# Attention over 1601 keys, 32 batches on one core: the products with V of a batch's last two key tiles move behind the next batch's first scores

## The edit

The call of `products` for tiles 11 and 12 leaves the end of a batch's step. It stands now in the next batch's step, right behind the scores of its tile 0 and ahead of the key side of slot 0. The last batch's pair follows after the loop. No instruction is added or taken away.

```diff
                         if q is None and t >= KT - 4:
                             turn_w_fc(t - (KT - 4))
                         scores(b, t)
+                        if t == 0 and prev is not None:
+                            for before in (KT - 2, KT - 1):
+                                products(prev, before)
                         uses = SLOTS[t] if q is not None else []
                         first = (len(uses) + 1) // 2
                         for n in uses[:first]:
@@
                             spread_totals(prev, ring[3])
                         for n in uses[first:]:
                             key_use(q, r, n)
-                    for before in (KT - 2, KT - 1):
-                        products(b, before)
-
                 for n in range(len(NUMBERED)):
                     key_use(fixed(0), fixed(1), n)
                 for i in range(2):
@@
                 step(fixed(NB - 3), fixed(NB - 2), fixed(NB - 1), None)
                 step(fixed(NB - 2), fixed(NB - 1), None, None)
+                for before in (KT - 2, KT - 1):
+                    products(fixed(NB - 1), before)
                 spread_totals(fixed(NB - 1), sc[0])
```

## The program it belongs to

```python
def _L0_xattn_ref(Q, K, V, W_Q, b_Q, W_K, b_K, W_V, b_V, W_O, b_O):
    q = _split_heads(Q @ W_Q + b_Q)
    k = _split_heads(K @ W_K + b_K)
    v = _split_heads(V @ W_V + b_V)
    scores = jnp.einsum('bhqd,bhkd->bhqk', q, k) * inv_sqrt_dk
    weights = jax.nn.softmax(scores, axis=-1)
    out = jnp.einsum('bhqk,bhkd->bhqd', weights, v)
    B, _, S, _ = out.shape
    combined = out.transpose(0, 2, 1, 3).reshape(B, S, D_MODEL)
    return combined @ W_O + b_O
...
x = x + _L0_xattn_ref(_layernorm(x, axis=-1), ctx_1024, ctx_1024, ...)
x = x + _L0_attn_ref(_layernorm(x, axis=-1), ...)
x = x + _L0_ffn_ref(_layernorm(x, axis=-1), ...)
```

## The kernel as it stood

| | |
|---|---|
| time, median of 3 (lowest, highest) | 1643.61 us (1643.29, 1645.2) |
| profiled execution, its own time | 1642.6 us |
| its span in the trace | 1640.8 us |
| granted TensorE clock, mean | 0.98 |
| TensorE matmul busy | 1545.2 us (94%) |
| TensorE weight load busy | 1146.0 us (70%) |
| VectorE busy | 1047.4 us (64%) |
| ScalarE busy | 964.9 us (59%) |
| GpSimd busy | 282.1 us (17%) |

### Profiler output for the unedited kernel

One profiled execution on the slowest core, in us unless ns is written; L12 is line 12 of the kernel. 1 busy time (PEld: TensorE's weight loads), 2 busy tenths in 40 slices (PEclk: granted clock), 3 DMA queues, 4 the chain that ended last, 5 costly groups with the idle time before them and its releaser, 6 DMA issues. The chain is left out here.

```text
span 1640.8 us, 54137 instructions
## 1 busy us (share of the span) xinstructions
PE 1545.2 (94%) x23612; PEld 1146.0 (70%) x23612; DVE 1047.4 (64%) x2140; ACT 964.9 (59%) x1713; POOL 282.1 (17%) x229
## 2 busy tenths in 40 slices
PE   5989999999999999999999999999997489999997
PEld 3557777776767777777776777777775378888886
DVE  5476666666666666666666666666667656666651
ACT  3456666666666666666666666666653345545442
POOL 4441111122211111112221111111100101111100
PEclk9989999999999999999999999999998789999998
DMA  6434444444444444444544444444331200000000
GB/s 204 141 112 120 117 115 120 113 109 141 108 105 105 118 117 115 118 112 112 137 113 105 105 115 116 116 118 118 70 88 37 77 1 7 7 7 7 7 7 13
DMA packets 84251, 150.70 MB, mean 92 GB/s; under 512 B 41744, under 2 KB 50208, under 8 KB 84016
## 3 DMA queue, kind: packets, MB, share of 16 engines
q1 hardware_dynamic: 82896, 146.65, 33.8%
q10 hardware_dynamic: 1120, 0.59, 0.1%
HBM read 64.29 MB, written 4.19 MB: 42 GB/s over the span
## 5 line engine op out<-in xcount | busy, mean ns | idle before, releaser
L782 DVE TENSOR_REDUCE mx<-ring 128x1 f32<-128x512 f32 x768 | 487.3, 683 | 229.8 <-PE ring L928 229.4
L735 ACT ACTIVATE PR<-sc 128x512 f32<-128x512 f32 (+1 forms) x832 | 451.1, 598 | 96.6 <-PE sc L956 92.5
L672 POOL TENSOR_TENSOR cTl<-ctx_w,cTh 128x1024 f16<-128x1024 f32 x120 | 198.8, 1656 | 872.5 <-ACT cTh L698 861.1
L956 PEld LDWEIGHTS sc<-QS,KS 128*128 128x128 f16 (+1 forms) x3328 | 217.7, 99 | 60.8 <-issue 2.3
L956 PE MATMUL sc<-QS,KS 128*128 128x128 f16 (+1 forms) x3328 | 256.1, 220 | 1.8 <-ACT PR L735 0.9
L972 PE MATMUL out_ps<-PR,V 128*32 128x64 f32 x13312 | 252.6, 222 | 4.6 <-issue 1.8
L193 DVE SCALAR_TENSOR_TENSOR Kl<-ring,bk_c,Kh 128x512 f16<-128x512 f32 x240 | 152.1, 634 | 159.5 <-ACT Kh L188 159.5
L928 PE MATMUL ring<-KS,QS 96*128 96x512 f16 x768 | 251.3, 383 | 2.7 <-DVE mx L782 2.7
L972 PEld LDWEIGHTS out_ps<-PR,V 128*32 128x32 f32 x13312 | 205.9, 110 | 64.9 <-ACT PR L735 34.6
L200 ACT COPY V<-ring 128x512 f32<-128x512 f32 (+1 forms) x217 | 120.4, 555 | 192.3 <-PE ring L181 192.3
L188 ACT ACTIVATE Kh<-ring,bk_c 128x512 f16<-128x512 f32 x240 | 143.0, 596 | 149.0 <-PE ring L166 143.7
(11 more groups left out here) (186 smaller groups left out, 1681.2 us busy)
## 6 DMA issues: line engine op xcount, KB each, us to landing
ctx_w<-in_ctx_T SPq DMA_DIRECT2D x32, 1601.0 KB, 7.6
KS<-Kh SPq DMA_DIRECT2D x512, 100.1 KB, 2.2
KS<-Kl SPq DMA_DIRECT2D x256, 100.1 KB, 2.2
QS<-q_rows SPq DMA_DIRECT2D x192, 16.0 KB, 1.9
xN<-in_x SPq DMA_DIRECT2D x4, 512.0 KB, 10.6
out_dram<-res SPq DMA_DIRECT2D x8, 256.0 KB, 2.1
q_rows<-qh SPq DMA_DIRECT2D x2, 512.0 KB, 2.6
q_rows<-ql SPq DMA_DIRECT2D x2, 512.0 KB, 3.1
```

The costliest lines, as they stand in the source:

```text
L672: pool.tensor_tensor(cTl[n % 2][:, :, w], ctxT[n % 2][:, :, w], cTh[n % 2][:, :, w], ALU.subtract).then_inc(ctx_split, 1)
L735: act.activation(PR[p_buf(b, t)][0:m, 512 * (j % 2):512 * (j % 2) + 512], sc[j % SC][0:m, :], ACT.Exp).then_inc(exped, 1)
L782: dve.tensor_reduce(mx[:, p, g:g + 1], bank[:, :], AX.X, ALU.max).then_inc(out_ring["B"], 1)
L956: last = pe.matmul(sc[j % SC][0:r, P * i:P * i + P], KS[b.par][:, p, P * t:P * t + r], QS[b.n % 3][:, p, :], start=True, stop=True)
```

## Measured

Run time went up by 1.2%.

| | before | after |
|---|---|---|
| time, median | 1643.45 us | 1659.77 us (1658.77 to 1664.67) |
| ratio to before | | 1.0115, 95% interval 1.0091 to 1.014 |
| span of the profiled execution | 1640.8 us | 1657.0 us |
| TensorE matmul busy | 1545.2 us | 1542.9 us |
| granted TensorE clock, mean | 0.98 | 0.981 |

The change makes the kernel 16.3 us slower by the two medians (the one before is now of four executions, 1643.45 us). Their quotient is 1.0099; the recorded ratio, 1.0115, is worked out in another way and can differ from the quotient of medians by up to 0.2%, here and in the experiments. TensorE is busy for as long as before (2.3 us less) and its clock is the same, so the added time is time in which it stands still.

The account below looks back on a forecast made before the run. TensorE, working in order, was taken to bound the attention: 0.41 us of waits removed and about 1.0 us added make 0.60 us a boundary, 31 x 0.60 = 18.6 us, so 1643.6 + 18.6 = 1662.2 us, range 1657 to 1667.

Parts of the forecast that it names:

- TensorE bounds the attention: At a batch's end, TensorE's waits count: its later instructions move 0.60 us at each of 31 boundaries, 18.6 us.
- The scores of the next batch's tile 0, moved to the front, wait for the last exponentials: At a batch boundary, halves 0 and 1 wait for tile 12's exponentials on their banks: about 1.0 us of new waits.
- The moved products lose their own waits: Tile 12's products no longer wait 0.20 and 0.21 us for exponentials: 0.41 us removed per boundary.
- 64 products in one run take 1.19 us: Behind the next scores, the products of tiles 11 and 12 run unbroken at 18.5 ns each, 1.19 us.
- A score half takes 0.23 us: Half 1 of the next batch's tile 0 starts at about 683.37 and takes 0.23 us, ending the scores at 683.60.
- The later `select` on VectorE is not awaited: After the moved products, `select` shifts too, but nothing awaits it for some microseconds.
- the rival: Experiments' theory: products end about 1.0 us later, so waiting work, above all VectorE's `select`, is late; no chance given.
- The strongest way to the other side: Tile 0's scores find their banks free: 31 x 0.41 = 12.7 us gained, 1630.9 us; faster by over 0.2%: chance 0.03.

## Afterwards

### Why the prediction was right, and where its terms were off

The prediction said 1662 us (1657 to 1667); the kernel took 1659.77 us. Moved to the front, the next batch's first scores had to wait 0.90 us for the exponentials that read their banks, and ready work stood behind them. That mechanism was forecast; three sizes were off, and the errors of the two that enter the sum partly cancelled. Step by step:

1. **TensorE bounds the attention, and what it waits for at a batch's end comes back in the time.** Right. A batch took 37.35 us before and 37.90 us after, 0.55 us more, and the time rose by 16.3 us over 31 boundaries.
2. **The scores of the next batch's tile 0, moved to the front, wait for the last exponentials of the batch before, because they write the same two score banks.** Right, and this is the main cause of the slowdown. In the trace after, TensorE ran out of key-side work, waited 0.72 us for ScalarE before the first score half, and a further 0.18 us between the halves, 0.90 us where about 1.0 was forecast. The moved products of tile 11, whose data had been ready, stood behind in the queue. With the order of the change kept and the three score banks used in turn across batches, so that the first half found its bank free and the second waited for the exponentials of the last half but one, the kernel took 1643.43 us beside 1642.03 us for the one before, a ratio of 1.0012 (0.9997 to 1.0027) instead of 1.0115, and a batch 37.43 us instead of 37.90. Used in turn in the kernel before, the banks changed nothing (1643.42 us, ratio 1.0004). The Trainium skill, TensorE: Matmul & The Clock Gate, section "The mechanism", says that matmuls stay in strict order, and only weight loads are pulled ahead; the trace agrees: the products came at 691.36 us, behind the waiting scores, though half of them waited for nothing.
3. **The moved products lose their own waits, 0.41 us a boundary.** They did lose them, but they were worth more. The waits of the products' weight loads for exponentials fell from 34.6 us to 22.1 us in total, 12.5 us or 0.40 us for each of 31. The 64 products as a whole, though, took 683.73 - 682.19 = 1.54 us before and 1.03 us after, 0.51 us less. That is still less than what the scores lost, because before the change tile 11's products filled the first 0.49 us of the time in which the last exponentials ran.
4. **64 products in one run take 1.19 us.** Too long: they took 692.39 - 691.36 = 1.03 us. The rate of 18.5 ns had been read from 55 products whose block began interleaved with transposes; a block of 64 alone takes 16.1 ns each. That the transposes made the difference was not tested.
5. **A score half takes 0.23 us.** Too short for the one ahead of the products: its weights started to load at 691.02 us and those of the products at 691.35 us, 0.33 us. The two errors, 0.16 us too much and 0.10 us too little, leave 0.54 us a boundary where 0.60 us was forecast, and that is the difference of 2 us in the time. That they had opposite signs was luck.
6. **The later `select` on VectorE is not awaited.** Right for the boundaries in the steady stretch: VectorE, which frees the products' buffer for the next batch by `select`, waited 35.0 us for the later products, in 31 waits, but the first products of the next batch come microseconds later. As the cause of the slowdown, a later end of the products was the rival, and it fell: with the order of the change and the banks used in turn they still ended 0.5 us later than before, and the kernel took no more than 1.0027 of the time, where half of the loss would have been 1.005. Only at the last boundary, where no key side stands between, did TensorE wait for it, once 0.90 us:

```profile
1257.34 0.65 PE L972 MATMUL out_ps<-PR,V 128*32 128x64 f32 x32 [0.90 <-DVE o_sel L822]
```

The strongest way to the other side had been that the banks are free after all, for a gain of 12.7 us. In this kernel they are not, but using them in turn across batches makes the first half's free. With both tiles' products moved that gained nothing (1643.43 us): the second half still waited 0.41 us. With the banks used in turn and only the last tile's products moved, so that tile 11's products fill the time before the scores, the kernel got faster, 1636.21 us, ratio 0.9954 (0.994 to 0.9969). The same split with the banks as they were took 1646.03 us, 1.0031 (1.0019 to 1.0043).

### What to carry to other kernels

Putting work that waits for an engine behind other work pays only if that other work does not wait for the same engine by another way: look up what last used the buffers that it writes, here two PSUM banks read by the very exponentials that the products waited for. Work whose data are ready belongs in the time of the wait, ahead of what waits; this change moved the earlier tile's products, which had filled that time, behind the wait as well. And a count of turns that is no multiple of the number of buffers (26 halves, 3 banks) lets a restart at buffer 0 meet the newest users, where going on in turn would meet the oldest.

### What the runs showed of the hardware

Blocks of the small 128x32 matmuls had a fixed price on TensorE here. At a granted clock of 1.00, 32 of them took 0.59 us and 64 took 1.03 us up to the next instruction, so the second 32 cost 0.44 us and a block about 0.15 us besides; the full-width scores ahead of such a block took 0.55 us instead of 0.46 us. The single records show where it falls: 0.15 us lie between the start of the last score and that of the first product, and again between the last product and the next score, against 0.06 us from the last score to the first projection of V. By these times a split of one block into two around the scores costs 0.24 us a boundary, half of what it was to bring. The Trainium skill, TensorEngine Tiling (Array Packing), section "Key Properties", says that a change of tiling mode drains TensorE. These times fit that, but no run separated the drain from other causes.
